# Releasing the gathers of a batch in parts, in a two-layer graph network

### Which function is being tuned?

```python
h = jnp.maximum(_layernorm(x), 0.0)
# layer 1: q, k, v = h @ Wq + bq, h @ Wk + bk, h @ Wv + bv, 4 heads of 32
alpha = jnp.einsum('ehc,ehc->eh', q[dst], k[src]) / math.sqrt(C)
# softmax of alpha over the edges of one dst
out = jax.ops.segment_sum(v[src] * alpha[:, :, None], dst, num_segments=n)
x = x + out.reshape(n, H * C) + (h @ Wskip + bskip)
h = jnp.maximum(_layernorm(x), 0.0)
# layer 2
h_self, hn = jnp.split(h @ W_kernel + W_bias, 2, axis=-1)
send = hn[src] + (edge_features @ We_kernel + We_bias)
send = send * jnp.clip(in_degree[dst], 1, None)[..., None]
x = x + h_self + jax.ops.segment_sum(send, dst, num_nodes)
```

### Which lines change?

Layer 1: the sixth to tenth gather of batch k also wait until TensorE has made the first two groups of products `gather_q` of batch k-2. Layer 2: instead of one wait for all of batch k-4, each pair of gathers waits for the activations of its own two tiles of batch k-4.

```diff
@@ gathers
             def gathers(k):
                 wait(pool, A.vw, k - 3)
                 for t in range(B):
+                    if t == 5:
+                        wait(pool, A.qe, 3 * (k - 2) + 2)
                     n = B * k + t
@@ gathers1
             def gathers1(k):
-                wait(pool, R.relu, 2 * B * (k - 3))
                 for t in range(B):
+                    if t % 2 == 0:
+                        wait(pool, R.relu, 2 * B * (k - 4) + 2 * (t + 2))
                     n = B * k + t
```

### What did one profiled run look like?

One profiled execution on the slowest core, in us unless ns is written; L12 is line 12 of the kernel. 1 busy time (PEld: TensorE's weight loads), 2 busy tenths in 40 slices (PEclk: granted clock), 3 DMA queues, 4 the chain that ended last, 5 costly groups with the idle time before them and its releaser, 6 DMA issues.

```text
span 2437.0 us, 37235 instructions
## 1 busy us (share of the span) xinstructions
PE 1738.2 (71%) x12145; PEld 1605.2 (66%) x12146; DVE 1335.8 (55%) x3827; ACT 1027.3 (42%) x2500; POOL 984.5 (40%) x1021
## 2 busy tenths in 40 slices
PE   6889916767777778777767427777677777777678
PEld 4667716766676767666667327676667766777667
DVE  8998705666666666666667414343434333444335
ACT  5768814333434434334333114343334343343333
POOL 0100063444444445444543364444444544444440
PEclk9999958888888888888888658888888888888889
DMA  7879752444444434344433324443344444444442
GB/s 216 257 261 312 257 154 62 119 118 117 119 126 111 127 110 128 110 127 110 129 108 88 95 63 103 97 103 92 96 98 102 103 98 98 100 101 102 97 99 57
DMA packets 162399, 302.88 MB, mean 124 GB/s; under 512 B 104084, under 2 KB 107674, under 8 KB 157245
## 3 DMA queue, kind: packets, MB, share of 16 engines
q1 hardware_dynamic: 121349, 201.19, 28.5%
q0 software_dynamic: 40896, 99.90, 16.9%
HBM read 196.84 MB, written 104.12 MB: 123 GB/s over the span
## 4 chain that ended last, share of the span: by engine, by line
PE 49%; issue 21%; another core or an unknown queue 13%; DVE 12%; ACT 3%; DMA 2%; SPq 0%; DVEq 0%; ACTq 0%
PE ps_b L1738 6%; PE ps_b L1881 5%; PE ps_b L1883 5%; PE ps_b L1882 5%; PE ps_b L1759 4%; PE ps_b L1867 4%; PE ps_b L1660 3%; PE ps_b L1855 3%; PE ps_b L1747 2%; PE ps_b L1734 2%; PE ps_b L1866 2%; PE ps_b L1784 2%; PE ps_b L1721 1%; PE ps_b L1792 1%
## 5 line engine op out<-in xcount | busy, mean ns | idle before, releaser
L754 POOL DMA_INDIRECT sb_kv<-kv_rows,sb_src_all x500 | 499.6, 999 | 701.7 <-DVE sb_vw L1119 359.0
L781 POOL DMA_INDIRECT sb_kv<-x_rows,sb_src_all x500 | 472.2, 944 | 587.2 <-ACT sb_vw L1576 381.8
L1573 ACT ACTIVATE sb_hn<-sb_xn 100x128 f32<-100x128 f32 x500 | 241.9, 484 | 660.6 <-remote 387.6
L1881 PE MATMUL ps_b<-sb_w,sb_hT 128*100 128x128 f32 x1000 | 244.4, 333 | 196.7 <-issue 99.9
L1881 PEld LDWEIGHTS ps_b<-sb_w,sb_hT 128*100 128x100 f32 x1000 | 173.5, 210 | 209.6 <-issue 208.1
L1277 DVE COPY sb_hT<-ps_b 128x400 f32<-128x400 f32 x250 | 142.5, 570 | 208.9 <-remote 117.1
L1883 PE MATMUL ps_b<-sb_weaug,sb_memberT 66*100 66x128 f32 x1000 | 235.1, 321 | 18.8 <-issue 18.7
L1882 PE MATMUL ps_b<-sb_w,sb_hT 128*100 128x128 f32 x1000 | 236.5, 325 | 8.4 <-issue 8.2
L1734 PE MATMUL ps_b<-sb_bsplit,sb_ones_b 128*100 128x512 bf16 x150 | 73.7, 492 | 234.0 <-issue 190.7
L1576 ACT ACTIVATE sb_vw<-sb_kv 128x128 f32<-128x128 f32 x500 | 239.4, 479 | 0.0
L1501 ACT ACTIVATE sb_hn<-sb_xn,sb_nstat 100x128 f32<-100x128 f32 x500 | 231.2, 495 | 12.3 <-DMA sb_xn<-in_x 12.3
(11 more groups left out here) (169 smaller groups left out, 3551.3 us busy)
## 6 DMA issues: line engine op xcount, KB each, us to landing
kv_rows<-sb_kv SPq DMA_DIRECT2D x27, 1120.0 KB
sb_xn<-x_rows SPq DMA_DIRECT2D x50, 507.8 KB
sb_xn<-in_x SPq DMA_DIRECT2D x50, 500.0 KB
out_rows<-sb_xo SPq DMA_DIRECT2D x49, 500.0 KB
x_rows<-sb_xo SPq DMA_DIRECT2D x24, 1015.6 KB
sb_kv<-in_edge_attr SPq DMA_DIRECT2D x500, 32.0 KB
sb_kv<-in_x SPq DMA_DIRECT2D x28, 560.0 KB
kv_rows<-sb_xn SPq DMA_DIRECT2D x13, 1120.0 KB
```

The costliest lines, as they stand in the source:

```text
L754: pool.indirect_dma_start(out=kvs[:, k % 4, t, :], out_offset=None, in_=kv_rows, in_offset=bass.IndirectOffsetOnAxis(ap=src_all[:, n:n + 1 ...
L781: pool.indirect_dma_start(out=xs1[:, k % 4, t, :], out_offset=None, in_=x1, in_offset=bass.IndirectOffsetOnAxis(ap=src_all[:, n:n + 1], ax ...
L1573: nc.scalar.activation(hn1[:, t, :], xn1[:, k % 4, t, 0:D], ACT.Relu, scale=xn1[:, k % 4, t, D:D + 1], bias=xn1[:, k % 4, t, D + 1:XW]).th ...
L1881: nc.tensor.matmul(to, haT[:, n, t % 2, 0, :], w1[:, 0:D], start=True, stop=False)
```

### How long did it take before?

| | before |
|---|---|
| median of 3 runs, us | 2458.51 (2444.8 to 2458.62) |
| profiled execution, us | 2438.82 |
| its span, us | 2437.0 |
| mean granted clock of TensorE | 0.833 |
| busy: TensorE, VectorE, ScalarE, GpSimd | 71%, 55%, 42%, 40% |
| gathers of layer 1 (first to last start, us) | 312.5 to 1308.2, 500 of 999 ns |
| gathers of layer 2 (first to last start, us) | 1376.2 to 2367.6, 500 of 944 ns |

### What was predicted before the run?

The prediction took TensorE, which stops in each batch and then runs at half clock, to bound both layers. Layer 1 gaining 0 and layer 2 about 60 us, 2458.5 - 60 gave about 2400 us, range 2300 to 2475.

### Faster or slower?

The kernel now needs 12.0% less time.

| | before | after |
|---|---|---|
| median of 10 runs, us | 2440.4 (2416.95 to 2458.62) | 2144.45 (2128.03 to 2155.34) |
| ratio | | 0.8803, 95% interval 0.8767 to 0.8839 |
| profiled span, us | 2437.0 | 2141.0 |
| first to last gather of layer 1, us | 312.5 to 1308.2: 995.7 | 314.6 to 1138.0: 823.4 |
| first to last gather of layer 2, us | 1376.2 to 2367.6: 991.4 | 1199.3 to 2069.5: 870.2 |

Of the 296.0 us that the span lost, layer 1 gave 172.3 and layer 2 gave 121.2, by the first and last start of their gathers.

A forecast was written before the change was run, and what follows sets the result against it.

The forecast's parts named there:

- TensorE bounds both layers and stops in each batch: Both layers: TensorE, not the gathers, bounds; idle 3.9 us a batch in layer 2, 4.7 us in layer 1.
- Layer 1 would gain 0: Layer 1: sixth gather already started about when its products were made, every gather keeps two batches of slack; gain 0.
- A sixth of 345 us back in layer 2, 60 us: Layer 2: stops and half clock cost 7 us a batch, 345 us in all; a sixth returns, about 60 us.
- The burst "together with the loads and stores beside it" holds TensorE up: Both layers: ten gathers in a burst, with loads and stores, delay something TensorE needs; no separate size given.
- The rival, a second stop in each batch as spread gathers meet loads in every phase: Layer 2: TensorE stops twice a batch, 1 us more for each of 50, 2510 us; chance 0.17 slower by over 1%.

### Why the direction was right and the size wrong

The main cause: ten gathers back to back held up the word that TensorE's products were done, so ScalarE and VectorE started late, TensorE ran out of work and then came back at half clock. The change opens gaps in the row of gathers. The proof is layer 1, where the change adds one wait of about 1 us to GpSimd and removes nothing: with that wait alone the kernel took 0.913 of the time before, and TensorE's idle time before the bias product, the first of a projection, fell to 36.0 us (286 us with the gathers of layer 1 as before, on the same chip). With half of layer 1's gathers left out instead, it took 0.885, and 44.9 us of that idle time were left.

- **TensorE bounds both layers and stops in each batch: right.** Stops and half clock (0.50, 1.2 GHz) were the time to be had. In layer 1 a batch went from 995.7 / 50 = 19.9 to 823.4 / 50 = 16.5 us. TensorE was busy 440.92 of 600 us before and 467.94 after, so of the 3.4 us saved some 1.7 are idle time and 1.8 shorter work, the granted clock being 1.00 between 500 and 1100 us where it was 0.84. Before, 30 stops in that stretch were over 2 us long; after, none.
- **Layer 1 would gain 0: wrong, and this is the step that failed.** The prediction saw that the sixth gather already started at about the time of the products it was to wait for, and that it had two batches of slack, and concluded that moving it changes nothing. By the records that was so: in one batch the products end at 821.52 us and the sixth gather starts at 822.00. But VectorE, which waits for the same products, had the word of them only at 823.90. And the point was not when the gathers land, it was that GpSimd stands still for about 1 us (56.4 us in 47 waits) just when TensorE's transposes must be reported: ScalarE's copy of them began a median of 2.97 us after their record's end before, and 0.18 us after the change. Layer 1 gave 172 us of the 294 in both layers.
- **A sixth of 345 us back in layer 2, 60 us: too small.** It was 121 us, about a third, and with the waits by pairs alone, on another chip, the kernel took 145 us less. The term was mis-sized: of the 2.4 us that a batch saved, some 1.4 were idle time and 1.0 shorter work (TensorE was busy 363.95 of 500 us before and 385.93 after, and the clock rose from 0.82 to 0.88 between 1500 and 2000 us). Only 0.7 us a batch came from the stop before the projection, 196.7 us in all before and 160.1 after. That these waits, too, work by gaps in the row of gathers is likely, but no run shows it.
- **The burst "together with the loads and stores beside it" holds TensorE up: half wrong.** With the node loads cut to a tenth the kernel took 2550.46 us against 2558.17, and with half of the gathers' bytes in layer 1 2569.81 against 2554.73 (one run each). Neither the node loads nor the gathers' bytes made a difference; the stores and the edge loads were not tried.
- **The rival, a second stop in each batch as spread gathers meet loads in every phase: it did not come.** Between 1500 and 2000 us, some 29 batches of layer 2, TensorE stopped 27 times for over 1 us before the projection, for 4.7 us at most; before the change it was 25 times in 25 batches, for up to 7.7 us.

Why the wait did more than a pause: a pause of GpSimd of 1 us at the same gather, tied to nothing, gave 0.961. It removed the stop before the bias product, but in 15 batches between 500 and 1200 us VectorE then waited 6.0 to 7.6 us for other products, and the pause came only 4 us into that wait. A wait for TensorE's own products moves the gap with TensorE's pace; that this is the whole difference is argued, not shown.

What stays open: which part of a gather does it (its issuing on GpSimd, the handling of its rows, or its completion), and whether TensorE's work or only its signal is late. No run here separates these. The Trainium skill, "SBUF — State Buffer", section "Who interferes with whom", says that a DMA never contends with a compute engine and that TensorE and ScalarE wait for nobody at the ports of SBUF. The half of the bytes that changed nothing agrees with that as far as bytes go; but read as "gathers can't slow TensorE" it would be wrong here, where leaving out half of those of layer 1 gave a ratio of 0.885.

### What carries over to other kernels?

When a consumer of TensorE starts microseconds after the record of its producer has ended, and a row of indirect DMAs is being issued at that time, look at the gaps in the row, not at bytes or landing times. Split the row with a wait on the engine that suffers, where slack allows it: here it cost GpSimd about a microsecond a batch, and the kernel with that wait alone took 0.913 of the time. And count a stop of TensorE twice, as idle time and as the slow clock behind it.

### What did the runs show of the hardware?

- Gathers of 128 rows issued every 1.25 us delayed the start of ScalarE behind a transposition of TensorE by 5.8 us in the batch shown (822.37 to 828.15 us) and by a median of 2.97 us; a gap of 0.98 us between two gathers brought it to about 0.1 us (817.38 to 817.50; median 0.18). Halving a row from 256 to 128 numbers made no difference (4.49 us, as with layer 1 unchanged on a chip of the same speed).
- TensorE's granted clock fell from 1.00 to 0.50 (2.4 to 1.2 GHz) after the engine had been idle for some microseconds, and not with the shorter stops after the change in layer 1 (1.83 us at most from 500 to 1100 us, where the clock was 1.00). The Trainium skill, "TensorE: Matmul & The Clock Gate", section "HAM oscillation — how this bites in real kernels", describes the same pattern, gaps that slow the work behind each of them; the trace agrees.
- The same kernel took 2440.4 us in one set of runs and 2558.17 and 2554.73 us on the two chips of the experiments, so parts of a change should be compared only with runs of before on their own chip.
